# A two-layer gated cross-attention block on one core: weight-product pieces moved into the first steps of both attentions, a weight split moved ahead of the one-hots

**Trace summary.** The page is one execution under the profiler, slowest core; times in us unless marked ns, Lnnn a source line. Parts: engine busy times, 40 slices in busy tenths (PEclk is TensorE's granted clock), DMA queues, the critical chain, the costliest instruction groups (busy, mean ns, idle before and its releaser), DMA issues. The chain is left out here.

```text
span 1234.0 us, 28658 instructions
## 1 busy us (share of the span) xinstructions
PE 1129.0 (91%) x8636; PEld 893.2 (72%) x8637; DVE 819.1 (66%) x1640; ACT 670.6 (54%) x2255; POOL 554.6 (45%) x637
## 2 busy tenths in 40 slices
PE   6699999958769999999999999996899999978898
PEld 4478888855448888888888888784677777755443
DVE  4789999968736655555554454365688888874653
ACT  2489999935234433333333332344788888864553
POOL 4677777756023222222222220135899999831100
PEclk9789999989779999999999999998999999998999
DMA  5251000026333342222222231211111111000012
GB/s 176 69 173 35 1 1 1 1 80 212 120 82 83 95 112 76 73 75 74 77 77 76 66 76 49 95 52 46 32 32 35 35 35 35 19 1 1 33 36 69
DMA packets 93528, 77.49 MB, mean 63 GB/s; under 512 B 49108, under 2 KB 84048, under 8 KB 93329
## 3 DMA queue, kind: packets, MB, share of 16 engines
q1 hardware_dynamic: 86641, 57.93, 16.2%
q0 software_dynamic: 6816, 18.62, 5.6%
HBM read 47.69 MB, written 18.61 MB: 54 GB/s over the span
## 5 line engine op out<-in xcount | busy, mean ns | idle before, releaser
L1337 ACT ACTIVATE work<-banks,b_cols 128x256 f32<-128x256 f32 x312 | 130.7, 470 | 274.6 <-PE banks L1270 273.8
L578 ACT ACTIVATE work<-banks,nmax 128x77 f32<-128x77 f32 x1024 | 271.9, 384 | 0.6 <-issue 0.2
L697 PE MATMUL banks<-region_b,work 128*128 128x256 f16 x1920 | 222.8, 275 | 3.3 <-DVE x_res L513 3.3
L1289 PE MATMUL banks<-region_b,work 128*128 x1872 | 223.6, 273 | 0.0
L697 PEld LDWEIGHTS banks<-region_b,work 128*128 128x128 f16 x1920 | 189.2, 99 | 26.4 <-DVE work L501 2.9
L1289 PEld LDWEIGHTS banks<-region_b,work 128*128 128x128 f16 x1872 | 181.5, 98 | 23.5 <-issue 0.2
L1353 DVE CAST work<-work 128x512 f16<-128x512 f32 x156 | 71.9, 461 | 182.7 <-ACT work L1337 182.3
L631 POOL TENSOR_TENSOR work<-work,srec 128x1232 f32<-128x1232 f32 x64 | 144.0, 2250 | 40.7 <-DVE srec L530 23.9
L1245 POOL COPY idx_ring<-slot_token 128x2 int32<-128x2 int32 x39 | 8.9, 229 | 293.8 <-issue 244.0
L478 DVE TENSOR_REDUCE smax<-banks 128x6 f32<-128x462 f32 (+1 forms) x192 | 108.9, 580 | 44.9 <-PE banks L662 42.6
L578 ACT ACTIVATION_READ_ACCUMULATOR work<-banks,nmax 128x1 f32 x512 | 132.2, 259 | 0.0
(11 more groups left out here) (225 smaller groups left out, 1691.5 us busy)
## 6 DMA issues: line engine op xcount, KB each, us to landing
ys<-work SPq DMA_DIRECT2D x39, 256.0 KB, 2.3
region_a<-in_L_ffn_W SPq DMA_DIRECT2D x31, 256.0 KB, 2.8
region_b<-in_L_ffn_W SPq DMA_DIRECT2D x7, 1024.0 KB, 8.1
x_res<-in_x SPq DMA_DIRECT2D x4, 1024.0 KB, 11.1
xs<-region_b SPq DMA_DIRECT2D x8, 512.0 KB, 3.5
out<-x_res SPq DMA_DIRECT2D x8, 512.0 KB, 2.9
wkv_early<-in_L_xattn_w_kv SPq DMA_DIRECT2D x6, 256.0 KB, 3.6
work<-xs,idx_ring POOLq DMA_INDIRECT x78, 3.2
```

The lines of the kernel that those rows point to most:

```text
L578: nc.scalar.activation(S[:, par, h * SK:(h + 1) * SK], pS[:, b, at:at + SK], ACT.Exp, bias=nmax[:, par, h:h + 1], scale=softmax_scale, **s ...
L697: last = nc.tensor.matmul(pO, PT[:, par, pp, j, :], VW[:, pv, b2, j, :], start=(n == 0), stop=(n == 3 * J - 1))
L1289: last = nc.tensor.matmul(pY[:, s, :], hh[:, b, ph, k, s * P:(s + 1) * P], wB[:, bass.ds(e, 1), o:o + D].rearrange("p a m -> p (a m)"), st ...
L1337: nc.scalar.activation(hf[:, b % 2, k * TT:(k + 1) * TT], banks[:, b, k * TT:(k + 1) * TT], ACT.Gelu, bias=b1f[:, bass.ds(e * FC + (2 * b ...
```

**Timings so far.**

| what | value |
|---|---|
| median of 3 runs | 1235.08 us (1234.93 to 1237.66) |
| the profiled execution: its own time | 1235.86 us |
| the profiled execution: span | 1234.0 us |
| busy: TensorE (PE), VectorE (DVE), ScalarE (ACT), GpSimd (POOL) | 91%, 66%, 54%, 45% |
| mean granted clock of TensorE, share of full speed | 0.962 |

**Task.**

```
x = x + tanh(g_xattn[0]) * L0_xattn(layernorm(x), ctx)       # k, v = split((ctx @ W_kv + b_kv) by head)
x = x + tanh(g_ffn[0])   * L0_ffn(layernorm(x))              # 8 experts, the 2 best of a token, gelu
x = x + tanh(g_xattn[1]) * L1_xattn(layernorm(x), ctx)       # q = layernorm_affine(x) @ w_q, k, v = ctx @ w_kv
x = x + tanh(g_ffn[1])   * L1_ffn(layernorm(x))              # low rank: U1, V1, gelu, U2, V2

def L0_xattn(q, c):
    logits = einsum('bhqd,bhkd->bhqk', qh, k) / sqrt(16)
    return einsum('bhqk,bhkd->bhqd', softmax(logits), v) @ W_o + b_o

def L0_ffn(x):
    probs, idx = top_k(softmax(x @ Wg + bg), 2)               # routing
    ...
```

**Change tried.** It does three things. In the setup of layer 0 each engine waits for its own loads instead of for all eight, K is projected ahead of V, all K spreads run on GpSimd batch by batch, and the last 4 of the 12 VW pieces are computed within the attention's steps -2 to 0 (the ramp); the splits of the experts' first weights come two steps later. In layer 1's folding the last 4 VW pieces move to the ramp too, G and VW pieces alternate one to one, G's waits are cut in two, and the gathers and additions of the first tiles' expert outputs are issued ahead of the folding. In the gating stage the fourth weight difference goes ahead of the one-hot products, and VectorE's small steps that are independent share one wait.

```diff
-        s_w = sem("setup_weights_loaded")
+        s_w = sem("ctx_loaded")
+        s_wk = sem("kv_weights_loaded")
+        s_wo = sem("out_weights_loaded")
+        s_wg = sem("gates_loaded")
...
         def setup():
 
-            def k_spread_lo(engine, b):
+            def k_spread(part, b, done):
 
                 for c in range(C):
-                    engine.tensor_tensor(
-                        G0[:, 1, b, c, :].rearrange("p (h k) -> p h k", k=SK),
-                        kT0[:, 1, c, b * SK:(b + 1) * SK].unsqueeze(1).to_broadcast([P, H // C, SK]),
-                        mask16.unsqueeze(2).to_broadcast([P, H // C, SK]), ALU.mult).then_inc(s_g0l, 1)
+                    nc.gpsimd.tensor_tensor(
+                        G0[:, part, b, c, :].rearrange("p (h k) -> p h k", k=SK),
+                        kT0[:, part, c, b * SK:(b + 1) * SK].unsqueeze(1).to_broadcast([P, H // C, SK]),
+                        mask16.unsqueeze(2).to_broadcast([P, H // C, SK]), ALU.mult).then_inc(done, 1)
 
             def sync(sp):
                 sp.dma_start(ctx_sb[0:SK], a["ctx_1024"].rearrange("b k d -> k b d")).then_inc(s_w, 16)
...
-                sp.dma_start(wkv0, a["L0_xattn_W_kv"].rearrange("(c p) n -> p c n", p=P)).then_inc(s_w, 16)
-                sp.dma_start(wo0, a["L0_xattn_W_o"].rearrange("(c p) n -> p c n", p=P)).then_inc(s_w, 16)
-                sp.dma_start(bkv[0:1], a["L0_xattn_b_kv"].rearrange("(a n) -> a n", a=1)).then_inc(s_w, 16)
-                sp.dma_start(b_row[:], a["L0_xattn_b_o"].rearrange("(a n) -> a n", a=1).to_broadcast([P, D])).then_inc(s_w, 16)
...
+                sp.dma_start(bkv[0:1], a["L0_xattn_b_kv"].rearrange("(a n) -> a n", a=1)).then_inc(s_wk, 16)
+                sp.dma_start(wo0, a["L0_xattn_W_o"].rearrange("(c p) n -> p c n", p=P)).then_inc(s_wo, 16)
...
-                early(0)
                 pool.wait_ge(s_kl, 1)
-                for b in range(B - 1):
-                    k_spread_lo(nc.gpsimd, b)
-                early(1)
+                k_spread(1, 0, s_g0l)
+                for b in range(1, B):
+                    k_spread(0, b, s_g0)
+                    k_spread(1, b, s_g0l)
+                    if b < B - 1:
+                        early(b - 1)
                 return 2
...
             def scalar(act):
-                act.wait_ge(s_w, 8 * 16)
-                nc.scalar.activation(gtanh[:], gates[:], ACT.Tanh).then_inc(s_gt, 1)
+                act.wait_ge(s_c, 8)
+                table_for(ACT.Tanh)
                 act.wait_ge(s_ct, 1)
                 nc.scalar.copy(ctxT[:], banks[:, 0:2, 0:KB]).then_inc(s_ctc, 1)
-                act.wait_ge(s_kc, 1 + 2 * C)
+                act.wait_ge(s_kc, 1 + C)
                 nc.scalar.copy(kT0[:, 0], k_full).then_inc(s_kh, 1)
-                for b in range(B):
-                    vw_hi(act, b)
+                act.wait_ge(s_wg, 4 * 16)
+                nc.scalar.activation(gtanh[:], gates[:], ACT.Tanh).then_inc(s_gt, 1)
+                for v in range(8):
+                    vw_hi(act, *vw_place(v))
+                table_for(ACT.Exp)
+
+            def vw_place(v):
+                return v // len(VGROUPS), (v % len(VGROUPS),)
+
+            def scalar_ramp(act, s):
+                if s == -2:
+                    vw_hi(act, *vw_place(8))
+                if s == 0:
+                    for v in range(9, 12):
+                        vw_hi(act, *vw_place(v))
+
+            def vector_ramp(dve, s):
+                if s == -2:
+                    vw_lo(dve, *vw_place(8))
+                if s == -1:
+                    vw_lo(dve, *vw_place(9))
+                if s == 0:
+                    vw_lo(dve, *vw_place(10))
+                    vw_lo(dve, *vw_place(11))
+
+            def vw_group(pe, v):
+                b, group = vw_place(v)
+                pe.wait_ge(s_vb, C * (b + 1))
+                vw_product(pe, b, VB0[:, b % 2], W0, C, wo0, group)
+
+            def tensor_ramp(pe, s):
+                if s == -2:
+                    vw_group(pe, 8)
+                if s == -1:
+                    vw_group(pe, 9)
+                    vw_group(pe, 10)
+                if s == 0:
+                    vw_group(pe, 11)
+                    pe.wait_ge(s_vl, len(VGROUPS) * B)
+                    pe.wait_ge(s_g0, C * B)
+                    pe.wait_ge(s_g0l, C * B)
 
...
-                pe.wait_ge(s_w, 8 * 16)
+                pe.wait_ge(s_w, 16)
...
-                for s in (1, 0):
...
-                for b in range(B):
-                    pe.wait_ge(s_vb, C * (b + 1))
-                    vw_product(pe, b, VB0[:, b % 2], W0, C, wo0)
-
-                pe.wait_ge(s_g0, C * B)
-                pe.wait_ge(s_g0l, C * B)
+                pe.wait_ge(s_wo, 16)
+                for v in range(8):
+                    vw_group(pe, v)
+
+                pe.wait_ge(s_g0, C)
+                pe.wait_ge(s_g0l, C)
 
...
-                dve.wait_ge(s_w, 8 * 16)
+                dve.wait_ge(s_wk, 2 * 16)
...
-                dve.wait_ge(s_gt, 1)
...
                 for g in range(C):
+                    nc.vector.tensor_scalar(k_full[:, g], banks[:, g, 0:KB], bias_cols[:, 0, g:g + 1], AS,
+                                            ALU.add, ALU.mult).then_inc(s_kc, 1)
+                dve.wait_ge(s_kv, 3)
+                for g in range(C):
                     nc.vector.tensor_scalar(vT0[:, g], banks[:, 2 + g, 0:KB], bias_cols[:, 1, g:g + 1], None,
                                             ALU.add).then_inc(s_kc, 1)
-                dve.wait_ge(s_kc, 1 + C)
+                dve.wait_ge(s_kc, 1 + 2 * C)
                 dve.wait_ge(s_c, 13)
...
                 v_spread(0)
                 v_spread(1)
-                dve.wait_ge(s_kv, 3)
-                for g in range(C):
-                    nc.vector.tensor_scalar(k_full[:, g], banks[:, g, 0:KB], bias_cols[:, 0, g:g + 1], AS,
-                                            ALU.add, ALU.mult).then_inc(s_kc, 1)
-                for b in range(B):
-                    vw_lo(dve, b)
-                    if b + 2 < B:
-                        v_spread(b + 2)
-                    if b in (B - 3, B - 2):
-                        early(b + 3 - B)
-                    if b == B - 2:
-                        dve.wait_ge(s_kl, 1)
-                        k_spread_lo(nc.vector, B - 1)
-
-            return sync, gpsimd, scalar, tensor, vector
+                dve.wait_ge(s_gt, 1)
...
+                for v in range(8):
+                    vw_lo(dve, *vw_place(v))
+                    if v in (2, 5):
+                        v_spread(2 + v // len(VGROUPS))
+                    if v in (3, 6):
+                        early(v // len(VGROUPS) - 1)
+
+            return sync, gpsimd, scalar, tensor, vector, scalar_ramp, tensor_ramp, vector_ramp
...
+            def drive(eng, step, first, tail, ramp=lambda eng, s: None):
 
                 for s in range(first, LO):
                     step(s, s % 2, s // 2)
+                    ramp(eng, s)
                 with eng.Fori(0, (HI - LO) // UNROLL) as i:
                     for k in range(UNROLL):
...
                     tail, rest = vector_after(dve)
-                    drive(dve, step, FIRST + EARLY, tail)
...
                         if ok(s - 1):
                             t, q = s - 1, 1 - par
                             act.wait_ge(tp_done, t + 1)
@@ -592,7 +630,7 @@
                             nc.scalar.copy(xT[:, par, 0], pX).then_inc(xhi_done, 1)
                     scalar_before(act)
                     tail, rest = scalar_after(act)
...
-                            w1_lo(pool, s)
+                        if layer == 0 and ok(s - 2):
+                            w1_lo(pool, s - 2)
                         if ok(s):
...
+                            tensor_ramp(pe, s)
                             if s in tail:
...
-                    w2_difference(pe, 1)
-                    w2_difference(pe, 2)
+                    for q in range(1, W2_BEFORE):
+                        w2_difference(pe, q)
...
                         hot(g, g % 2)
-                    w2_difference(pe, W2_BEFORE - 1)
 
                 @block.vector
                 def _(dve):
...
-                    def link(instruction):
-
-                        count[0] += 1
-                        instruction.then_inc(s_r, 1)
+                    def link(*instructions):
+
+                        for instruction in instructions:
+                            count[0] += 1
+                            instruction.then_inc(s_r, 1)
                         dve.wait_ge(s_r, count[0])
...
-                    for e in range(E):
-                        link(nc.vector.tensor_tensor_scan(incl[:, e, :], ones_t, pTot[:, :, e], 0.0, ALU.mult, ALU.add))
+                    link(*[nc.vector.tensor_tensor_scan(incl[:, e, :], ones_t, pTot[:, :, e], 0.0, ALU.mult, ALU.add)
+                           for e in range(E)])
```

(174 more changed lines are left out.)

21 lines of the change are left out of this document (10 added, 11 removed).

**Forecast.** The prediction took three stretches to be bound by chains between engines, not by one full engine: routing 5.8, setup 2 and second attention 5 us, about 13 us off 1235.1, giving 1222.5 us, range 1214 to 1230.

**After the run.** The edit saved 1.1% of the run time.

| | before | changed |
|---|---|---|
| median of 4 runs | 1235.87 us (1234.93 to 1237.66) | 1221.97 us (1217.70 to 1223.20) |
| the profiled execution: its own time | 1235.86 us | 1217.70 us |
| the profiled execution: span | 1234.0 us | 1216.0 us |

The ratio is 0.9885, with a 95% interval of 0.9857 to 0.9912: 13.9 us less. Of these 18 us, 14.2 lie in the three stretches that the change touches; 2.3 us more lie behind the first product with VW of layer 1, where this trace takes 354.86 us to its end, the kernel before 357.13 us, and two other kernels with the changed kernel's code there 357.20 and 357.24 us.

What follows compares the result with a forecast made beforehand.

Steps and rivals of the forecast that it cites:

- Routing: Gating stage: fourth difference ahead of the one-hots gives about 4.5 us, shared waits and other pairs about 1.3; 5.8 us together.
- Layer 0's setup: Before the first attention: first scores could start some 10 us sooner, most of it given back in the ramp; 2 us kept.
- most is given back, I keep 2 us: Layer 0's ramp: piece 9's split waits for ScalarE's copy, the second step for all twelve splits; 2 us remain.
- The chain of VW products: Layer 0's setup: the projections' earlier start goes to K alone, so these products start no sooner than before.
- Layer 1: Second attention: earlier gathers remove the 4.46 us stall; first scores about 14 us sooner, some 9 given back, 5 us kept.
- the slower case: Both ramps: blocked VectorE delays them beyond the serial part's shrinking, some 5 us per attention; 1239.5 us; chance of slower 0.03.
- VectorE held in its split of piece 9: Ramps: this split waits for ScalarE's copy behind sixteen exponentials of 3.56 us; takes back some 9 us in layer 1.

**Why the prediction was right, and where a term of it was off.**

The change took 13.9 us off 1235.9 us (ratio 0.9885, 0.9857 to 0.9912, or 10.9 to 17.7 us); 1222.5 us was forecast and 1221.97 us measured. The main cause is twofold. In routing, TensorE's fourth weight difference left the tail of the stage: put alone on the kernel before it shortens routing by 4.35 us, and the whole change by 5.72 us (33.59 to 27.87). In layer 1's folding (its weight products, from the first G product of keys and query weights to the first scores), the gathers and additions of the first tiles' expert outputs moved ahead of VectorE's splits, which had stood behind a wait of 3.69 us for gathered rows: put alone on the kernel before, the move takes 0.76% (ratio 0.9924, 0.9894 to 0.9954), 9.4 us, off the time. The moves of VW pieces (products of values and output weights) into the attentions' first steps, up to the first product with VW (the ramps), most of the diff, give 2.2 us in layer 1 by one trace of either, and nothing that can be measured in layer 0.

- Routing was forecast to give 5.8 us, 4.5 by the order and 1.3 by shared waits. It gave 5.72, of which 4.35 and 1.4. VectorE's 4.69 us of idle time in front of the experts became 0.33 us, and the piece fitted into the time in which TensorE waited for the one-hots (3.89 us idle before). The eight scans went from 2.00 to 1.00 us when they share one wait. The Trainium skill, in Perfetto Trace Analysis, Optimizing Scalar/DVE Operations, says that the fixed data-access cost of a VectorE instruction shows about twice over in its profiled latency, since the write-acknowledgement half overlaps with the next instruction. The scans, 0.25 us apart with a wait behind each and 0.125 us apart without, agree with such an overlap. The gain is a fixed amount rather than a half: two products of 128x256 that share a wait take 0.76 us together, where each had taken 0.42 us.
- Layer 0's setup was forecast to give 2 us: first scores 10 us sooner, 8 us given back. The shape holds (scores 8.3 us sooner in the changed kernel, 5.9 with this part alone), but the best figure for the term is nothing: with layer 0's part alone the time is that of before (0.9996, 0.9977 to 1.0016). This is the step that the runs bear out least, "most is given back, I keep 2 us": the ramp gives back all that can be measured, though the interval doesn't exclude the 2 us. A smaller step of it missed too. The chain of VW products was to start no sooner than before, and it started 1.3 us sooner (18.42 for 19.75 us), but the eighth split, which the first scores follow, was over 1.0 us later (40.27 for 39.29 us). The 2.9 us by which the changed kernel's profile leads at its first product with VW are within what its own code varies: that product starts at 71.06, 72.84 and 76.23 us in three traces of it, and at 74.00, 71.61 and 73.37 us in three of the old code. One source of it is the clock: the first scores' twelve products take 1.75 us in the changed kernel's trace and 3.26 us in that of layer 0's part alone.
- Layer 1 was forecast to give 5 us: first scores 14 us sooner, 9 given back. In the profiles of before and after the scores are 14.5 us sooner and the ramp 8.95 us longer, which leaves 5.6 us. But the profile of before is the shortest of three traces of the old code in this stretch: from the first G product to the first product with VW it takes 86.88 us, and 90.87 and 89.83 us in the two other traces where layer 1 is untouched. Against the mean of the three, 89.2 us, the changed code's 81.3 us (81.4 in a second trace of it) gain 7.9 us (first scores 15.3 us sooner, ramp 7.4 us longer). With routing's 5.7 us that is 13.6 of the measured 13.9 us. So by these figures layer 1's term was some 3 us too small, half of it because the ramp gives back 7.4 us and not 9, and layer 0's up to 2 us too large. The two errors cancelled. Its main mechanisms hold, but that its total came within 0.6 us of the median is luck.
- The terms as written add up to 12.8 us, which is 1222.3 us from 1235.1 and not 1222.5, and the slower case to 1239.3 us and not 1239.5; nothing hangs on either 0.2 us.
- What the forecast did not separate is which part of layer 1's change carries it. The early gathers alone do: with nothing else changed the stall of 4.46 us goes, the products behind it go from 4.47 to 2.37 us, as the granted clock over them is 1.00 where it was 0.51, and the stretch is 79.7 us, 1.6 us less than with the whole of layer 1's change. With the ramp pieces taken out of the changed kernel it is 83.5 us. So the rest of layer 1's change (one-to-one order, split waits, ramp) adds nothing to the gathers in these traces. Between the two kernels that have the early gathers and no pieces in the ramp, folding is 2.4 us shorter with the old order (50.91 for 53.30 us): with the new one TensorE waits 0.53, 0.46 and 1.47 us within it, the last ahead of the trailing VW pieces. Whether the rest costs time in the runs is open, as each number is one trace, and neither the order nor the split waits were tried alone.
- VectorE held in its split of piece 9 was forecast, and is there: 9.15 us idle in layer 1 and 3.95 in layer 0. The wait was put down to ScalarE's copy standing behind the sixteen exponentials. In layer 1 that is about half of it: the exponentials are over at about 834.1 us, and ScalarE then waits 4.21 us more, for a transposed tile that TensorE delivers only after pieces 9 and 10 (6.31 us) and the next scores, and that it copies ahead of the piece. With the copy of piece 9 moved one step ahead, VectorE's wait fell to 2.43 us and layer 1's ramp by 3.7 us. In layer 0 the same edit brought the first product with VW no sooner (71.32 for 71.06 us): the exponentials came 4.0 us later. How much of that is the edit's is open, since the first scores also ran at the lower clock in that trace (3.26 us for 1.75) and the products that the copy waits for started 2.1 us later. The time of that kernel is 0.9828 of before (0.9778 to 0.9879), an interval that overlaps the changed kernel's, so a gain over it is not shown by the times.

**What to carry to other kernels.**

Look first for a wait that one engine's order puts on another near the end of a stage: a weight split moved into TensorE's idle time and gathers issued ahead of the work that needs their rows gave nearly all of these 14 us, with some two dozen changed lines. Moving serial work into a pipeline's first steps made the first step start sooner and the ramp longer by nearly as much here (9.6 against 7.4 us in layer 1), so judge such a move by the start of the first steady product, not by the first scores. And measure each part of a large change alone: one of three here gave nothing that could be measured.

**What the runs showed of the hardware that was not expected.**

The first steps of an attention vary from run to run with TensorE's clock. The ramp of layer 1 in unchanged code took 28.69 us in a trace with a granted clock of 0.90 around it, and 31.17 us in one with 0.82:

```profile
840.00:877.00 37.00, 24.71 (x123) 14.49 (x122) 20.67 (x54) 21.93 (x108) 25.54 (x36) 0.90 0.10 29
```

```profile
838.00:877.00 39.00, 27.00 (x120) 15.34 (x119) 20.67 (x53) 21.92 (x108) 24.93 (x36) 0.82 0.10 28
```

The first line is the kernel before, the second the kernel with only the fourth difference moved; TensorE was busy for 24.71 and 27.00 us in them, so most of the difference is the same work run more slowly. It was idle a third of either stretch, and part of its work ran at 1.2 GHz in both: six score products of one form took 1.33 us at one place and 2.49 us at another. A single pair of profiles is therefore good to some 3 us in such a stretch. Routing repeated more closely: within 0.4 us over four traces of the new code (27.87, 27.53, 27.60 and 27.77 us), and within 0.9 us over three of the old one (33.59, 33.58 and 32.78 us).

A short idle time of TensorE can cost more than itself. In the kernel before, the 4.46 us stall in layer 1's folding was followed by sixteen products that took 4.47 us at a granted clock of 0.51; with the stall gone they took 2.37 us at 1.00. So 2.1 of the 7.3 us by which folding became shorter are the clock's.
